# Cross-attention over 1601 keys: scores cut at 800 instead of 1024 columns, probabilities turned five and eight tiles at a time

## What was changed

The score columns are cut into chunks of 400, 400, 400 and 402 instead of 512, 512, 512 and 66. The chunks of a half lie against a bank border from both sides, so that a half stays contiguous in PSUM: 800 columns around the border of the first two banks, 801 around that of the last two. Maximum and exponential work on these halves. The first turn has five tiles, the second eight.

```diff
+SCORE_CUTS = [0, 400, 800, 1200, EVEN_KEYS]
+SCORE_HALVES = [0, 800, KEYS]
+TURN_TILES = 2 * BANK // P
+FIRST_TURNS = KEY_TILES - TURN_TILES
...
+        half_starts = [BANK * (2 * half + 1) - (SCORE_CUTS[2 * half + 1] - SCORE_CUTS[2 * half]) for half in range(2)]
+        half_scores = [scores_flat[:, half_starts[half]:half_starts[half] + SCORE_HALVES[half + 1] - SCORE_HALVES[half]] for half in range(2)]
...
-                    for s in K_STARTS[2 * half:2 * half + 2]:
-                        w = min(BANK, EVEN_KEYS - s)
-                        last = nc.tensor.matmul(scores[:, s // BANK, 0:w], q_stack[parity][:, n].rearrange("p h q -> p (h q)"),
-                                                k_stack[:, n, s:s + w], start=True, stop=True)
+                    for c in (2 * half, 2 * half + 1):
+                        s, e = SCORE_CUTS[c:c + 2]
+                        at = BANK * c if c % 2 else BANK * (c + 1) - (e - s)
+                        last = nc.tensor.matmul(scores_flat[:, at:at + e - s], q_stack[parity][:, n].rearrange("p h q -> p (h q)"),
+                                                k_stack[:, n, s:e], start=True, stop=True)
...
-                    tiles = range(0, 8) if part == 0 else range(8, KEY_TILES)
+                    tiles = range(0, FIRST_TURNS) if part == 0 else range(FIRST_TURNS, KEY_TILES)
...
-                    cols = scores_flat[:, 0:A_COLS] if half == 0 else scores_flat[:, A_COLS:KEYS]
+                    cols = half_scores[half]
...
-                    t, m = (0, 8) if part == 0 else (8, KEY_TILES - 8)
+                    t, m = (0, FIRST_TURNS) if part == 0 else (FIRST_TURNS, KEY_TILES - FIRST_TURNS)
...
-                    lo, hi = (0, A_COLS) if half == 0 else (A_COLS, KEYS)
-                    nc.scalar.activation(probs[n % 2][:, lo:hi], scores_flat[:, lo:hi], ACT.Exp,
+                    lo, hi = SCORE_HALVES[half:half + 2]
+                    nc.scalar.activation(probs[n % 2][:, lo:hi], half_scores[half], ACT.Exp,
```

## The computation

```python
def _L0_xattn_ref(q, k, v, wq, bq, wk, bk, wv, bv, wo, bo):
    ...
    attn = jnp.einsum('bhqd,bhkd->bhqk', qh, kh) / SCALE
    score = jax.nn.softmax(attn, axis=-1)
    out = jnp.einsum('bhqk,bhkd->bhqd', score, vh)
    ...
x = x + _L0_xattn_ref(_layernorm(x, axis=-1), ctx_1024, ctx_1024, ...)
```

## Baseline

| | before |
|---|---|
| time, median of 3 runs | 2300.19 us (2295.97 to 2301.88) |
| profiled execution: its own time, its span | 2301.52 us, 2299.6 us |
| busy share of the span: TensorE, VectorE, ScalarE | 93%, 57%, 43% |
| granted TensorE clock, 60 to 760 us | 1.00 |
| TensorE busy, 60 to 760 us | 685.04 of 700 us |
| DMA share, 60 to 760 us | 0.75 |
| ScalarE's move of eight turned tiles, of five | 1023 ns, 701 ns |

### Its profile

The page is one execution under the profiler, slowest core; times in us unless marked ns, Lnnn a source line. Parts: engine busy times, 40 slices in busy tenths (PEclk is TensorE's granted clock), DMA queues, the critical chain, the costliest instruction groups (busy, mean ns, idle before and its releaser), DMA issues. The chain is left out here.

```text
span 2299.6 us, 40898 instructions
## 1 busy us (share of the span) xinstructions
PE 2133.6 (93%) x16434; PEld 1477.1 (64%) x16434; DVE 1310.4 (57%) x2298; ACT 997.3 (43%) x1870; POOL 332.9 (14%) x376
## 2 busy tenths in 40 slices
PE   7999999999999997999998899969999999797795
PEld 4777777777777764555554688845555555545795
DVE  4666566655656555555553334457777763766554
ACT  2555555555555553343333011125666664525121
POOL 3322222222222200000000000041000001000331
PEclk9999999999999999999999969988999999897798
DMA  8777777777767741000000312141121101114212
GB/s 242 174 165 179 174 176 170 172 175 174 165 159 176 178 95 35 6 12 6 6 1 1 130 43 111 56 113 24 26 37 25 37 13 40 40 19 174 104 49 78
DMA packets 103120, 216.24 MB, mean 94 GB/s; under 512 B 58626, under 2 KB 67980, under 8 KB 97557
## 3 DMA queue, kind: packets, MB, share of 16 engines
q1 hardware_dynamic: 99620, 204.78, 35.9%
q0 software_dynamic: 2208, 6.03, 0.8%
q10 hardware_dynamic: 1104, 2.82, 0.5%
HBM read 91.15 MB, written 15.20 MB: 46 GB/s over the span
## 5 line engine op out<-in xcount | busy, mean ns | idle before, releaser
L1182 DVE TENSOR_REDUCE L_xattn_maxima<-L_xattn_scores 128x1 f32<-128x1024 f32 (+1 forms) x256 | 253.8, 992 | 230.3 <-PE L_xattn_scores L1093 229.9
L1260 ACT ACTIVATE L_xattn_probs_t<-L_xattn_turned 128x1024 f32<-128x1024 f32 (+1 forms) x256 | 220.6, 862 | 332.8 <-PE L_xattn_turned L1105 332.8
L2147 DVE TENSOR_REDUCE shared_half_maxima<-shared_ring 128x1 f32<-128x578 f32 (+1 forms) x251 | 244.4, 991 | 90.7 <-PE shared_ring L2053 87.1
L2227 ACT ACTIVATE shared_exps<-shared_scores 128x512 f32<-128x512 f32 (+1 forms) x416 | 225.6, 594 | 123.4 <-PE shared_scores L2074 122.8
L1272 ACT ACTIVATE L_xattn_probs<-L_xattn_scores,L_xattn_maxima 128x1024 f32<-128x1024 f32 (+1 forms) x256 | 235.4, 925 | 36.5 <-DVE L_xattn_maxima L1185 36.4
L1105 PEld LDWEIGHTS L_xattn_turned<-ident,L_xattn_probs 128*128 128x128 f32 x1664 | 192.4, 141 | 74.0 <-issue 42.0
L1105 PE MATMUL L_xattn_turned<-ident,L_xattn_probs 128*128 128x128 f32 x1664 | 226.8, 274 | 7.8 <-ACT L_xattn_probs_t L1260 5.6
L1093 PE MATMUL L_xattn_scores<-L_xattn_k_stack,L_xattn_q_stack 128*128 128x512 f32 (+1 forms) x512 | 156.2, 386 | 19.4 <-ACT L_xattn_probs L1272 7.3
L2074 PE MATMUL shared_scores<-shared_q,shared_k 128*128 128x512 f32 (+1 forms) x416 | 154.9, 450 | 0.2
L2053 PE MATMUL shared_ring<-shared_k,shared_q 128*128 128x512 f32 x502 | 134.3, 366 | 12.9 <-DMA shared_q<-q_scratch 7.5
L694 POOL CAST cross_k_part<-L_xattn_k_part 128x400 fp32r<-128x400 f32 (+1 forms) x128 | 66.2, 517 | 490.2 <-DVE L_xattn_k_part L768 490.2
(11 more groups left out here) (410 smaller groups left out, 3500.3 us busy)
## 6 DMA issues: line engine op xcount, KB each, us to landing
L_xattn_k_stack<-cross_k_part SPq DMA_DIRECT2D x252, 200.2 KB, 4.2
L_xattn_k_stack<-L_xattn_k_part SPq DMA_DIRECT2D x252, 200.2 KB, 4.3
L_xattn_ctx<-in_ctx_t SPq DMA_DIRECT2D x8, 1602.0 KB, 8.0
ffn_task<-in_ffn_task SPq DMA_DIRECT2D x12, 1024.0 KB, 5.0
cross_ctx<-in_ctx_t SPq DMA_DIRECT2D x7, 1602.0 KB, 8.1
experts_w_in<-in_expert_in SPq DMA_DIRECT2D x8, 1024.0 KB, 11.1
shared_k<-k_scratch SPq DMA_DIRECT2D x64, 100.1 KB, 3.3
k_scratch<-L_xattn_shared_part SPq DMA_DIRECT2D x128, 32.0 KB, 1.7
```

What stands on the lines that cost most here:

```text
L1182: nc.vector.reduce_max(maxima[n % 2][:, half:half + 1], cols, axis=AX).then_inc(halves_maxed, 1)
L1260: nc.scalar.activation(probs_t[:, t:t + m, p * P:(p + 1) * P], turned_tiles[:, 0:m, :], ACT.Copy).then_inc(turned_moved, 1)
L2147: nc.vector.reduce_max(half_maxima[:, n, half:half + 1], found[:, 0:HALF_STARTS[half + 1] - HALF_STARTS[half]], axis=AX).then_inc(ring_max ...
L2227: nc.scalar.activation(exps[n % 2][0:m, h * BANK:(h + 1) * BANK], scores[0:m, h, :], ACT.Exp, scale=SCALE).then_inc(exps_done, 1)
```

## A guess before measuring

TensorE bounds each pair's first stretch, a VectorE-ScalarE chain the second. Per pair -0.30 + 0.04 + 0.05 = -0.21 us, over seven in eight of 128 pairs -23 us: 2277 us, range 2265 to 2293.

## Timing with the edit

The edit saved 0.8% of the run time.

| | before | changed |
|---|---|---|
| time, median | 2298.78 us (4 runs, 2295.97 to 2301.88) | 2280.8 us (4 runs, 2276.89 to 2282.75) |
| ratio to before | | 0.992, 95% interval 0.9908 to 0.9933 |
| profiled execution: its time, its span | 2301.52 us, 2299.6 us | 2276.89 us, 2275.0 us |
| granted TensorE clock over the span | 0.958 | 0.957 |
| first scores of the stage start at | 41.7 us | 40.8 us |

The kernel is faster by 18.0 us in the medians. The two profiled executions lie 24.6 us apart; 21.2 us of that is in the stage of the change (822.1 us from its first scores to its last before, 800.9 us after), 0.9 us ahead of it and 2.5 us behind it. The profiled execution after took as long as the fastest of the four runs, the one before nearly as long as the slowest, so the two flatter the change a little: the runs of one kernel alone spread over 6 us.

A forecast was written before the change was run, and what follows sets the result against it.

The forecast's parts named there:

- three tiles were worth 0.30 us of the first stretch: First stretch on TensorE: three of the eight turned tiles, which took 0.79 us, move to the second stretch, -0.30 us a pair.
- the chain would grow by the larger maximum, less the smaller exponential, plus the score columns: Second stretch: maximum +0.23 us, exponential -0.19 us, net +0.04 us; moved score columns lengthen the chain but cancel against the first stretch.
- the first turn would wait a little for the longer move ahead of it: First stretch: the first turn needs the previous pair's eight-tile move, behind a second exponential of 0.92 us; 0.05 us charged.
- The way to a slower time: First turn's wait gives back all 0.30 us, chain growth stays: +0.14 us a pair, 2318 us; slower given 0.08.
- every batch saves 0.21 us in seven of its eight pairs: Stage total: net -0.21 us for each of the seven pairs in eight that waited, of 128, making -23 us.
- TensorE works without a gap in every first stretch: From a pair's first scores to its second, TensorE runs scores, key projection and first turn without a gap.
- the one in eight for which no saving was counted: The pair in eight left out of the sum, which took -0.21 us only for the seven in eight that waited.

## Afterwards

### Why the prediction was right, and where it was off

Predicted were 2277 us in a range of 2265 to 2293, and 2280.8 us were measured: -18.0 us where -23 was forecast. The main cause is the one that was named. In the cross-attention each pair of heads has a first stretch that TensorE fills without a gap and a second one that ends when a chain through VectorE and ScalarE does, with TensorE idle about 0.3 us before it. Turning five tiles and then eight moves three tiles from the full stretch to the one with idle time. With the turns alone, and the scores cut as before, the kernel took 2272.43 us against 2298.7 us; with the cuts alone it took 2316.57 us. So the turns carry all of the gain, and the new cuts, by themselves a loss, take part of it back.

- That three tiles were worth 0.30 us of the first stretch: right. With the turns alone the first stretch of the fourth pair of a batch went from 2.68 to 2.36 us; with the whole change to 2.32 us, score columns included.
- That the chain would grow by the larger maximum, less the smaller exponential, plus the score columns: right. The maximum took 0.99 us for 758 ns before, the first exponential 0.93 us for 1.11, and the second stretch went from 2.94 to 3.09 us in seven pairs of eight. It stayed at 3.09 us when six and seven tiles were turned instead of five and eight, so the chain and not TensorE sets it. A column costs more in the maximum (1.045 ns, from 1225 ns for 1024 columns and 758 ns for 577) than in the exponential (0.85 ns). The Trainium skill gives 0.833 ns an element for ScalarE's functions ("ScalarE: Activation LUTs", section "Step-by-step: what each stage is for"), which the 0.85 ns here are near. It gives the reduction one speed only, the lowest ("VectorE: DVE Perf Modes", section "The perf-mode tier table"); the trace agrees in that 577, 801 and 1024 columns (758, 992 and 1225 ns) lie on one line.
- That the first turn would wait a little for the longer move ahead of it: right in kind, 0.05 us charged. The turn started 1.38 us after the key projection with a move of eight tiles and 1.35 us with one of seven, so 0.03 us. The way to a slower time, in which this wait ate the whole gain, did not come about in these pairs; in the last batch it did.
- That every batch saves 0.21 us in seven of its eight pairs, and that TensorE works without a gap in every first stretch: this is the step that failed. In the fourteen batches between the first and the last the total was near: a batch saved 1.54 us (median), where seven times 0.21 is 1.47. That is in part luck. The fourth pair did save 0.21 us (5.62 to 5.41), but the second saved 0.28 and the third only 0.10, since the key projection there waits for VectorE to empty the one projection bank (3.1 us in 13 waits, none before the change). The sixth, the one in eight for which no saving was counted, saved 0.10: its first stretch fell from 5.92 to 5.52 us, and its second, where the shared projection had left about 0.1 us of idle time, grew from 2.94 to 3.24. The first and the last batch each lost 1.65 us where 1.47 saved was forecast, 6.2 us between them.

The last batch has no key projection in its first stretches, as there is no next batch. TensorE is idle there until ScalarE has moved the tiles of the turn before. Its fifth pair, before and after the change:

```profile
842.33 0.71 PE L1093 MATMUL L_xattn_scores<-L_xattn_k_stack,L_xattn_q_stack 128*128 128x512 f32 x2
843.64 1.06 PE L1105 MATMUL L_xattn_turned<-ident,L_xattn_probs 128*128 128x128 f32 x8 [0.61 <-ACT L_xattn_probs_t L1260]
844.46 0.51 PE L1093 MATMUL L_xattn_scores<-L_xattn_k_stack,L_xattn_q_stack 128*128 128x512 f32 x2
```

```profile
819.33 0.60 PE L1100 MATMUL L_xattn_scores<-L_xattn_k_stack,L_xattn_q_stack 128*128 128x400 f32 x2
821.15 0.73 PE L1112 MATMUL L_xattn_turned<-ident,L_xattn_probs 128*128 128x128 f32 x5 [1.22 <-ACT L_xattn_probs_t L1267]
821.64 0.60 PE L1100 MATMUL L_xattn_scores<-L_xattn_k_stack,L_xattn_q_stack 128*128 128x400 f32 x2
```

The turn starts 1.82 us after the scores instead of 1.31, behind a longer second exponential (0.92 us for 0.74) and a longer move (1.02 us for 0.70). That is more than the three tiles give back, so the first stretch grows from 2.13 to 2.31 us. With the turns alone, where the second exponential is as short as before, it stayed at 2.12.

The first batch lost its time in its sixth pair alone, 3.4 us: TensorE sat idle for 1.81 us just before the end of the product with the values, and then ran the next stretch at a granted clock of 0.50 (1.2 GHz), read from 78 to 81 us, so that the shared projection held it for 2.86 us against 1.85 before the change. What it was idle for the trace does not show. At the same place it was idle for 1.68 us with six and seven tiles and 0.92 us with the cuts alone, without a low clock behind it, and for no such time before the change or with the turns alone.

Summed over all pairs the first stretches fell by 43.8 us and the second rose by 22.6: -21.2 us in the stage, by one profiled execution each. That is 2 us of the 5 us by which the forecast of -23 us was too large. The other 3 us, between the stage's -21.2 and the -18.0 us of the medians, are not placed: only one execution of each kernel was profiled, and the four runs behind each median spread over 6 us.

The two parts do not add up: -26.3 us for the turns and +17.9 us for the cuts make -8.4 us, but together they gave -18.0. About half of the difference shows in the profiled executions, in the second stretches. With eight tiles in them TensorE itself needs 3.05 us there in most pairs, even with the old cuts, so the longer chain of 3.09 us adds little; with five tiles the full growth from 2.94 to 3.09 us is lost. Summed, the cuts lengthened the second stretches by 18.6 us without the new turns and by 10.2 us with them, 8.4 us less; the first stretches take 3.4 us of that back (4.8 us shorter by the cuts without the new turns, 1.4 us with them). Where the other 4.6 us of the 9.6 lie is not shown.

That the cuts alone cost 17.9 us and not the 6 us that I expected before that run is explained in part only: the trace shows 13.8 us of it in the stage, 8.1 us of that in the third and seventh pairs, where moves out of the one projection bank come later. The rest is not placed; the runs of that kernel and of the one before spread over 4 and 6 us themselves.

### What to carry to other kernels

Where two stretches alternate, one full on an engine and the other ending with a chain of other engines, work that is free in its order belongs in the second, up to its slack and no further; the slack has to be read pair by pair, since a pair gains only up to its own slack, and for the last round apart, where the work that made the first stretch full may be missing: here the last batch lost 1.65 us where a middle one gained 1.54. Two edits that come together should be costed apart: here one was worth 26 us by itself and the other was a loss of 18 us. In a chain of a maximum and an exponential the split of the columns between two halves is not neutral, because a column costs the two engines different times.

### What the runs showed of the hardware

A matmul of 66 columns after one of 512 was no waste. Before, the next operation started 0.54 us after two matmuls of 512 columns and 0.35 us after one of 512 and one of 66; with 400 and 400 columns it started 0.45 us after. All three fit 0.43 ns a column and 0.05 us for each matmul (an estimate from those starts), so the even cut left TensorE's total for a pair's scores as it was (0.89 and 0.90 us). A turn of eight tiles is shown as busy for 1.04 us, but the operation behind it starts 0.79 us after it: the last quarter of a microsecond is the modelled end of the last matmul. On the matmul rows it hides a wait as short as that: of the 30.0 us that the weight loads for the scores sat idle before the change, those rows showed 4.7. Short waits are better read from the differences of start times.
